# A scan over 2048 steps: where the factor b enters the sum over states

## The chip, the cores and the metric

The kernel runs on the 8 cores of one Trainium2 chip. Each core computes one of 8 sequences (2048 positions x 1024 channels) and no core talks to another. The metric is the device time of the slowest core in microseconds. The kernel before takes 1414.9 us, the median of 3 runs (1413.52 to 1417.52).

## The reference

For each sequence x, with layernorm (ln) over channels:

```
u     = ln(x);  delta = softplus(u @ Wd.T + bd);  a = softplus(a_log) + 1e-4
state[d, n] = exp(-delta[t, d] * a[d, n]) * state[d, n] + delta[t, d] * b[d, n] * u[t, d]     # 16 states n for each channel d
y[t, d]     = sum over n of state[d, n]
x1    = x + ln(y @ Wo.T + bo)
h     = silu(q(ln x1) @ wq(w_gate).T) * (q(ln x1) @ wq(w_up).T);   out = x1 + ln(q(h) @ wq(w_down).T)
```

q rounds each row to 8-bit levels of its own maximum, wq rounds a weight to -1, 0 or 1 times its mean absolute value. The inner width is 4096. The change concerns the recurrence and y. It is linear in b: without b in the recurrence, state n is the old one divided by b[d, n], and y is the sum of b[d, n] times that state.

## The kernel before

Channels lie on the 128 partitions, time along the free axis. The 2048 steps are cut into five stretches ("quarters" q) of 512, 512, 512, 256 and 256 steps (LEN). In each there are 8 channel blocks x 16 states = 128 scans, so 640 scans k in all; four scans make a group u.

The work on scan k runs over four engines:
- GpSimd first multiplies delta*u for each channel block in place in `s_uT` (L848, bf16). For each scan it then makes `s_dun`, delta*u*b in f32, with b as a scalar for each partition (L860). `s_dun` has 3 buffers for stretches of 512 (and 6 halves for 256), so product k waits for scan k-3 (or k-6): function `place`.
- ScalarE makes exp(-delta*a) into `p_ab` in PSUM (L554), two buffers.
- VectorE runs the recurrence as one scan along time (L694): it multiplies by `p_ab`, adds `s_dun`, and writes `s_s` in bf16, 12 buffers. From the second stretch on it starts from the column `s_state`.
- TensorE sums 16 states into `p_y` in PSUM: for each group four matmuls with the identity `s_ident` as the stationary operand (L383).

ScalarE then copies `p_y` out (L563). For each group GpSimd saves the four last columns into `s_state` (L869), lane v. A scan of group u waits for the sums and the saves of group u-3.

Around this, each engine has lanes: generators that issue one step when called. The order in which they are called is written out by hand for each engine as a string of letters (ORDER_PE, ORDER_ACT, ORDER_DVE, ORDER_POOL, ORDER_SP), and each engine runs its order strictly one after the other. On GpSimd: a, LayerNorm of x; b, delta and delta*u; s, the products of the scans; v, the saves; p, weights; c and d, LayerNorms of stage two with the residual; f, the final LayerNorm; w, loads of square matrices.

The feed-forward weights are streamed twice from HBM through 5 staging slots `stg` of 512 KB. The first pass (96 slices) sums absolute values on VectorE (L741) and ScalarE (L590). In the second pass GpSimd scales each slice (lane p, L899), ScalarE takes the sign into `s_tg`, `s_tu` or `s_tq` (L601), and the slot is loaded again. `s_tg` and `s_tu` stay in SBUF; the down weights `s_tq` go back to HBM and are loaded as `s_td` for each chunk of 128 rows after all 96 slices are done. In GpSimd's order the p of the second pass stand between s and v, for example

```
...vpspspspspvpspspspspvpspspspspvpspsp...
```

TensorE's feed-forward (gate and up at L437, down at L472) for 16 chunks begins when the first chunk has passed the scans of the first stretch, the output projection (L402) and two LayerNorms.

Of the kernel before, what the change touches and what calls it, by code (L numbers as in the profile page):

```python
# [7 lines left out]
F32 = mybir.dt.float32  # L8
BF16 = mybir.dt.bfloat16
# [3 lines left out]
ALU = mybir.AluOpType  # L13
# [16 lines left out]
NQ = len(CHUNK)  # L30
FIRST = [sum(CHUNK[:q]) for q in range(NQ)]
LEN = [128 * n for n in CHUNK]
# [88 lines left out]

def place(k):
    q, i = k // 128, k % 128
    if LEN[q] > 256:
        return k % 3, 0, k - 2
    i += 128 * (q - min(j for j in range(NQ) if LEN[j] <= 256))
    return k % 3, 256 * (i // 3 % 2), (k - i - 2 + i % 3 if i < 6 else k - 5)


def build_nc():
    nc = bass.Bass("TRN2", target_bir_lowering=False)

# [21 lines left out]
    with ExitStack() as es:  # L156
        def SB(n, sh, dt):
            return es.enter_context(nc.sbuf_tensor(n, sh, dt))

        def SEM(n):  # L160
            return es.enter_context(nc.semaphore(n))
# [10 lines left out]
        s_uT = SB("s_uT", [128, 2, KC, 512], BF16)  # L172
        s_dl = SB("s_dl", [128, 2, KC, 512], BF16)
        s_s = SB("s_s", [128, 12, 512], BF16)
# [4 lines left out]
        s_t0 = SB("s_t0", [128, 2, D], F32)  # L179
        s_t2 = SB("s_t2", [128, D], BF16)  # L180
        s_q1 = SB("s_q1", [128, D], BF16)
        s_dun = SB("s_dun", [128, 3, 512], F32)
        s_bo = SB("s_bo", [128, D], BF16)
        s_bd = SB("s_bd", [128, KC], F32)
        s_nega = SB("s_nega", [128, KC * NST], F32)
        s_bprm = SB("s_bprm", [128, KC * NST], F32)
        s_ident = SB("s_ident", [128, 128], BF16)
# [18 lines left out]
        with ExitStack() as st:  # L206
            def PS(n, sh, dt):
                return st.enter_context(nc.psum_tensor(n, sh, dt))

            p_ab = PS("p_ab", [128, 2, 512], F32)  # L210
            p_y = PS("p_y", [128, 512], F32)
# [16 lines left out]
        def bank(i):  # L228
# [18 lines left out]
        g_st = [SEM(f"g_st{i}") for i in range(4)]  # L247
        t_lnT, a_lnT, t_q1T, a_q1T = SEM("t_lnT"), SEM("a_lnT"), SEM("t_q1T"), SEM("a_q1T")
        t_b, a_pr, a_sp, g_dl, g_du = SEM("t_b"), SEM("a_pr"), SEM("a_sp"), SEM("g_dl"), SEM("g_du")
        a_exp, g_dun, v_scan, g_sv, t_sum, a_y = (SEM("a_exp"), SEM("g_dun"), SEM("v_scan"), SEM("g_sv"),  # L250
                                                  SEM("t_sum"), SEM("a_y"))
        t_wo, a_wo, g_x1, v_q1 = SEM("t_wo"), SEM("a_wo"), SEM("g_x1"), SEM("v_q1")
        a_p1, v_p1, v_as, t_m, v_m = SEM("a_p1"), SEM("v_p1"), SEM("v_as"), SEM("t_m"), SEM("v_m")
# [90 lines left out]
        def _(h):  # L344
# [31 lines left out]
            def sums():  # L376
                for u in range(NSCAN // 4):
                    h.wait_ge(v_scan, 4 * u + 4)
                    if u % 4 == 0 and u > 0:
                        h.wait_ge(a_y, u // 4)  # L380
                    ln = LEN[u // 32]
                    for n in range(4):
                        i = h.matmul(p_y[:, 0:ln], s_ident[:], s_s[:, (4 * u + n) % 12, 0:ln],  # L383
                                     start=(u % 4 == 0 and n == 0), stop=(u % 4 == 3 and n == 3))
                    i.then_inc(t_sum, 1)
                    yield
# [92 lines left out]
            def ffn():  # L479
                for tc in range(NC):  # L480
                    yield from gate_up(tc, 0)
                    if tc > 0:
                        yield from down(tc - 1)
                    yield from gate_up(tc, 1)
                yield from down(NC - 1)

            lanes = {"a": first_ln(), "b": delta(), "s": sums(), "c": out_proj(), "d": q1_turn(),
                     "p": means(), "g": ffn()}
            h.wait_ge(d_cst, 112)
# [4 lines left out]
        def _(h):  # L494
# [18 lines left out]
            def first_ln():  # L513
                for tc in range(NC):
                    q = QOF[tc]
                    c = tc - FIRST[q]
                    h.wait_ge(t_lnT, tc + 1)
                    if q >= 2:
                        h.wait_ge(g_dun, 128 * (q - 1))
                        h.wait_ge(t_b, 8 * (q - 1))  # L520
                    h.activation(out=s_uT[:, q % 2, :, c * 128:(c + 1) * 128],  # L521
                                 in_=p_lnT[:].rearrange("p (k q) -> p k q", q=128), func=AF.Copy).then_inc(a_lnT, 1)
                    yield
# [103 lines left out]
            def final():  # L627
                for tc in range(NC):
# [3 lines left out]
                    else:  # L632
# [3 lines left out]
                    yield  # L636

            lanes = {"a": first_ln(), "b": delta(), "s": scans(), "y": to_y(), "c": out_proj(), "d": q1_turn(),
                     "p": weights(), "g": silu(), "t": q2_turn(), "f": final()}
            h.wait_ge(d_cst, 112)  # L640
# [12 lines left out]
        def _(h):  # L653
# [29 lines left out]
            def scans():  # L683
                for k in range(NSCAN):
                    q, u = k // 128, k // 4
                    if k % 4 == 0 and u >= 3:
                        h.wait_ge(t_sum, u - 2)
                        h.wait_ge(g_sv, min(u - 2, 32 * (NQ - 1)))
                    if q > 0 and k % 128 == 0:
                        h.wait_ge(g_sv, 32 * q)  # L690
                    h.wait_ge(a_exp, k + 1)
                    h.wait_ge(g_dun, k + 1)
                    b, at, over = place(k)
                    h.tensor_tensor_scan(s_s[:, k % 12, 0:LEN[q]], p_ab[:, k % 2, 0:LEN[q]],  # L694
                                         s_dun[:, b, at:at + LEN[q]],
                                         s_state[:, k % 128:k % 128 + 1] if q > 0 else 0.0,
                                         ALU.mult, ALU.add).then_inc(v_scan, 1)
                    yield
# [91 lines left out]
            def final():  # L790
                for tc in range(NC):
                    h.wait_ge(a_f, tc + 1)
                    stats(3, tc, s_f[:])
                    yield

            lanes = {"a": first_ln(), "s": scans(), "c": second_ln(), "d": third_ln(), "e": quant1(),
                     "p": weights(), "g": hidden(), "f": final()}
            h.memset(s_bo[:], 0.0).then_inc(v_bo, 1)
# [13 lines left out]
        def _(h):  # L812
# [38 lines left out]

            def scans():
                for k in range(NSCAN):
                    q, dc, n = k // 128, k % 128 // 16, k % 16
                    if n == 0:
                        h.wait_ge(g_du, 8 * q + dc + 1)
                    b, at, over = place(k)
                    if over > 0:
                        h.wait_ge(v_scan, over)
                    h.tensor_scalar(s_dun[:, b, at:at + LEN[q]], s_uT[:, q % 2, dc, 0:LEN[q]],  # L860
                                    s_bprm[:, k % 128:k % 128 + 1], 1.0, ALU.mult, ALU.mult).then_inc(g_dun, 1)
                    yield

            def states():
# [48 lines left out]
            def final():  # L913
                for tc in range(NC):
# [5 lines left out]
                    yield  # L920

            lanes = {"a": first_ln(), "b": delta(), "s": scans(), "v": states(), "c": second_ln(), "d": third_ln(),
                     "p": weights(), "w": square(), "f": final()}
            next(lanes["w"])
# [10 lines left out]
def _get_nc():  # L935
    global _NC_CACHE
    if _NC_CACHE is None:
        _NC_CACHE = build_nc()
    return _NC_CACHE
# [40 lines left out]
```

## Time and profile before

| | us |
|---|---|
| median of 3 runs | 1414.9 |
| profiled execution: span of the slowest core (core 0) | 1416.7 |
| the other cores' spans | 1403.5 to 1413.8 |
| TensorE busy | 1025.1 (72%) |
| VectorE busy | 1042.7 (74%) |
| ScalarE busy | 898.1 (63%) |
| GpSimd busy | 771.1 (54%) |

Engines: PE is TensorE, PEld its weight loads, DVE VectorE, ACT ScalarE, POOL GpSimd, SP the queue that issues most DMAs. L860 is line 860 of the kernel. Tiles are named without buffer numbers. A share of the span is a mean over stages in which different engines are loaded, so the stretches are told apart below.

### The profile page before, as it was taken

The numbers are of one execution on the slowest core, as the hardware profiler recorded it, in microseconds if no ns is written. First come the engines' busy times: TensorE is split into PE (matmuls) and PEld (weight loads), VectorE is DVE, ScalarE is ACT, GpSimd is POOL, SyncE is SP. The second block draws the span as 40 slices with busy tenths as digits, with TensorE's granted clock in tenths as the row PEclk, the third lists the DMA queues.
The fourth block names the chain that finished last, engine by engine and source line by source line (L and its number), as shares of the span: only waits on it lengthen the run. The fifth ranks groups of instructions, "written<-read, shape, count | busy, mean of one in ns | idle before, by whom it ended". The sixth has DMA issues, their size and how long they took to land.

```text
span 1416.7 us, 21053 instructions; the slowest of 8 cores (1403.5 to 1416.7 us)
## 1 busy us (share of the span) xinstructions
PE 1025.1 (72%) x5094; PEld 473.7 (33%) x5094; DVE 1042.7 (74%) x1390; ACT 898.1 (63%) x1348; POOL 771.1 (54%) x1116
## 2 busy tenths in 40 slices
PE   0445333231766588989899879899899989989994
PEld 0211000010322144444444434444444444444442
DVE  2468999555768898789999898888677887854221
ACT  0788777787869758855567864656775576533121
POOL 1476654899878765666445566464465643430000
PEclk9967555556878699999999999999999999999997
DMA  8996988799797683525624162474137341422442
GB/s 178 281 279 209 248 269 266 246 281 266 229 276 216 210 187 102 108 50 176 152 87 135 30 157 52 125 174 135 30 120 153 101 131 27 127 93 74 132 134 75
DMA packets 69387, 223.94 MB, mean 158 GB/s; under 512 B 7441, under 2 KB 11921, under 8 KB 69266
## 3 DMA queue, kind: packets, MB, share of 16 engines
q1 hardware_dynamic: 58642, 197.43, 44.8%
q0 software_dynamic: 10624, 25.17, 11.7%
q8 instruction: 43, 0.70, 0.2%
q14 instruction: 78, 0.64, 0.2%
HBM read 218.38 MB, written 20.97 MB: 169 GB/s over the span
## 4 chain that ended last, share of the span: by engine, by line
DVE 27%; PE 26%; issue 16%; POOL 11%; ACT 10%; DMA 8%; DVEq 1%; SPq 1%; POOLq 0%; ACTq 0%
DVE s_s L694 19%; PE p_gu L437 15%; POOL s_dun L860 8%; PE p_dn L472 5%; DMA stg<-wus 3%; ACT p_ab L554 2%; POOL stg L899 2%; DVE s_qs L772 2%; DMA stg<-wgs 1%; DMA s_onesf<-onesf 1%; PE p_y L383 1%; DMA s_td<-tdq 1%; PE p_wo L402 1%; ACT s_sg L615 1%; DVE s_h L768 1%
## 5 line engine op out<-in xcount | busy, mean ns | idle before, releaser
L554 ACT ACTIVATE p_ab<-s_dl,s_nega 128x512 f32<-128x512 bf16 (+1 forms) x640 | 380.2, 601 | 266.2 <-DVE s_s L694 264.3
L694 DVE TENSOR_TENSOR_SCAN s_s<-p_ab,s_state,s_dun 128x512 bf16<-128x512 f32 (+1 forms) x512 | 489.8, 1002 | 73.5 <-POOL s_dun L860 33.7
L860 POOL TENSOR_SCALAR s_dun<-s_uT,s_bprm 128x512 f32<-128x512 bf16 (+1 forms) x640 | 386.1, 608 | 257.1 <-DVE s_s L694 255.2
L383 PE MATMUL p_y<-s_s,s_ident 128*128 128x512 bf16 (+1 forms) x640 | 169.3, 395 | 215.5 <-DVE s_s L694 212.9
L437 PE MATMUL p_gu<-s_tu,s_q1T 128*128 128x512 fp8e4 x1024 | 240.1, 387 | 29.9 <-ACT s_sg L615 19.6
L472 PE MATMUL p_dn<-s_td,s_h 128*128 128x512 fp8e4 x1024 | 235.8, 382 | 6.1 <-ACT s_t L573 3.0
L437 PE MATMUL p_gu<-s_tg,s_q1T 128*128 128x512 fp8e4 x1024 | 231.2, 380 | 4.7 <-ACT s_tu L601 2.9
L694 DVE TENSOR_TENSOR_SCAN s_s<-p_ab,s_dun 128x512 bf16<-128x512 f32 x128 | 149.5, 1207 | 31.6 <-POOL s_dun L860 28.1
L383 PEld LDWEIGHTS p_y<-s_s,s_ident 128*128 128x128 bf16 x640 | 61.3, 105 | 318.8 <-issue 288.5
L768 DVE TENSOR_TENSOR s_h<-s_sg,p_gu 128x512 bf16<-128x512 bf16 x128 | 87.2, 683 | 98.2 <-PE p_gu L437 89.3
L437 PEld LDWEIGHTS p_gu<-s_tu,s_q1T 128*128 128x128 bf16 x1024 | 100.1, 99 | 155.4 <-issue 46.7
L819 POOL TENSOR_TENSOR s_rs<-s_nm,s_const 128x1 f32<-128x1 f32 x64 | 35.7, 557 | 204.9 <-DVE s_nm L674 204.9
L437 PEld LDWEIGHTS p_gu<-s_tg,s_q1T 128*128 128x128 bf16 x1024 | 100.1, 98 | 122.1 <-issue 6.8
L472 PEld LDWEIGHTS p_dn<-s_td,s_h 128*128 128x128 bf16 x1024 | 99.6, 99 | 121.6 <-issue 14.4
L899 POOL TENSOR_SCALAR stg<-stg,s_wsc,s_const 128x1024 f32<-128x1024 f32 x96 | 116.2, 1213 | 9.2 <-DMA stg<-wgs 3.4
L615 ACT ACTIVATE s_sg<-p_gu,s_r1g 128x512 bf16<-128x512 f32 x128 | 79.5, 687 | 34.2 <-PE p_gu L437 33.9
L623 ACT ACTIVATE s_h<-p_t 128x1024 bf16<-128x1024 int16 x64 | 61.3, 1020 | 34.3 <-PE p_t L456 34.3
L869 POOL COPY s_state<-s_s 128x4 bf16<-128x4 bf16 x128 | 24.3, 190 | 104.5 <-DVE s_s L694 103.8
L370 PE MATMUL p_b<-s_uT,s_w 128*128 128x512 bf16 (+1 forms) x320 | 67.8, 366 | 17.2 <-ACT s_uT L521 7.7
L772 DVE TENSOR_REDUCE s_qs<-s_h 128x1 f32<-128x2048 bf16 x32 | 73.1, 2285 | 3.3
L741 DVE TENSOR_REDUCE s_acc<-stg 128x1 f32<-128x1024 f32 x48 | 57.6, 1201 | 21.5 <-DMA stg<-wgs 18.8
L402 PE MATMUL p_wo<-s_w,s_dl 128*128 128x512 bf16 x256 | 65.2, 401 | 5.8 <-ACT s_t L573 3.1
(76 smaller groups left out, 1040.9 us busy)
## 6 DMA issues: line engine op xcount, KB each, us to landing
s_td<-tdq SPq DMA_DIRECT2D x128, 512.0 KB, 4.6
stg<-wgs SPq DMA_DIRECT2D x64, 512.0 KB, 6.9
stg<-wus SPq DMA_DIRECT2D x64, 512.0 KB, 6.0
stg<-wdns SPq DMA_DIRECT2D x64, 512.0 KB, 5.7
s_x<-x SPq DMA_DIRECT2D x32, 512.0 KB, 4.7
s_w<-wdT POOLq DMA_DIRECT2D x4, 2048.0 KB, 20.3
s_w<-woT POOLq DMA_DIRECT2D x4, 2048.0 KB, 19.2
out<-s_x SPq DMA_DIRECT2D x16, 512.0 KB, 4.3
```

The costliest lines, as they stand in the source:

```text
L370: i = h.matmul(p_b[ec % 2][:, 0:LEN[q]], s_w[:, kc, ec * 128:(ec + 1) * 128], s_uT[:, q % 2, kc, 0:LEN[q]], start=(kc == 0), stop=(kc == K ...
L383: i = h.matmul(p_y[:, 0:ln], s_ident[:], s_s[:, (4 * u + n) % 12, 0:ln], start=(u % 4 == 0 and n == 0), stop=(u % 4 == 3 and n == 3))
L402: h.matmul(o, s_dl[:, q % 2, kc, c * 128:(c + 1) * 128], s_w[:, kc, half * 512:(half + 1) * 512], start=(kc == 0), stop=False)
L437: i = h.matmul(bank(j % 5), s_q1T[:, tc % 5, kc, :], wt[:, 4 * grp + j % 4, kc * 512:(kc + 1) * 512], start=(kc == 0), stop=(kc == KC - 1))
L472: i = h.matmul(p_dn[:, half * 512:(half + 1) * 512], hs, s_td[:, n % 4, k4, half * 512:(half + 1) * 512], start=(kc == 0), stop=(kc == 31))
L554: h.activation(out=p_ab[:, k % 2, 0:LEN[q]], in_=s_dl[:, q % 2, dc, 0:LEN[q]], func=AF.Exp, scale=s_nega[:, k % 128:k % 128 + 1]).then_inc ...
L615: h.activation(out=s_sg[:, j, :], in_=bank(j), func=AF.Silu, scale=s_r1g[:, tc:tc + 1]).then_inc(a_si, 1)
L694: h.tensor_tensor_scan(s_s[:, k % 12, 0:LEN[q]], p_ab[:, k % 2, 0:LEN[q]], s_dun[:, b, at:at + LEN[q]], s_state[:, k % 128:k % 128 + 1] if ...
L768: h.tensor_tensor(hs[:, j * 512:(j + 1) * 512], s_sg[:, j, :], bank((4 + j) % 5), ALU.mult).then_inc(v_h, 1)
L772: step(h.tensor_reduce(qs[:, 4 + grp:5 + grp], hs, AX, ALU.max, apply_absolute_value=True))
L860: h.tensor_scalar(s_dun[:, b, at:at + LEN[q]], s_uT[:, q % 2, dc, 0:LEN[q]], s_bprm[:, k % 128:k % 128 + 1], 1.0, ALU.mult, ALU.mult).then ...
L899: h.tensor_scalar(stg[:, i % NSTG, :], stg[:, i % NSTG, :], s_wsc[:, 2 * wi + 1:2 * wi + 2], magic_ap, ALU.mult, ALU.add).then_inc(g_mg, 1)
```

## The change

GpSimd no longer multiplies delta*u by b. The scan reads `s_uT`, delta*u in bf16, as its added operand. GpSimd instead makes for each scan a 128 x 128 matrix diag(b) in bf16: the identity times b for each partition, into a ring of 16, `s_dg`. TensorE's sum takes this matrix as the stationary operand in place of the identity. `place` and `s_dun` are gone. A sum now waits for the four diagonals of its group; a diagonal waits, at each fourth, for the sum that last read its part of the ring. A scan no longer waits for GpSimd's product, but the first of 16 waits for delta*u. ScalarE's write into `s_uT` for a later stretch waits for the scans that read it. The orders of all engines are unchanged: letter s of GpSimd now makes a diagonal.

```diff
@@ TensorE, sums
                     h.wait_ge(v_scan, 4 * u + 4)
+                    h.wait_ge(g_dg, 4 * u + 4)
...
-                        i = h.matmul(p_y[:, 0:ln], s_ident[:], s_s[:, (4 * u + n) % 12, 0:ln],
+                        i = h.matmul(p_y[:, 0:ln], s_dg[:, (4 * u + n) % 16, :], s_s[:, (4 * u + n) % 12, 0:ln],
@@ ScalarE, first_ln
                     if q >= 2:
-                        h.wait_ge(g_dun, 128 * (q - 1))
+                        h.wait_ge(v_scan, 128 * (q - 1))
@@ VectorE, scans
+                    if k % 16 == 0:
+                        h.wait_ge(g_du, 8 * q + k % 128 // 16 + 1)
                     h.wait_ge(a_exp, k + 1)
-                    h.wait_ge(g_dun, k + 1)
-                    b, at, over = place(k)
                     h.tensor_tensor_scan(s_s[:, k % 12, 0:LEN[q]], p_ab[:, k % 2, 0:LEN[q]],
-                                         s_dun[:, b, at:at + LEN[q]],
+                                         s_uT[:, q % 2, k % 128 // 16, 0:LEN[q]],
@@ GpSimd, scans
-                    if n == 0:
-                        h.wait_ge(g_du, 8 * q + dc + 1)
-                    b, at, over = place(k)
-                    if over > 0:
-                        h.wait_ge(v_scan, over)
-                    h.tensor_scalar(s_dun[:, b, at:at + LEN[q]], s_uT[:, q % 2, dc, 0:LEN[q]],
-                                    s_bprm[:, k % 128:k % 128 + 1], 1.0, ALU.mult, ALU.mult).then_inc(g_dun, 1)
+                    if k >= 16 and k % 4 == 0:
+                        h.wait_ge(t_sum, k // 4 - 3)
+                    h.tensor_scalar(s_dg[:, k % 16, :], s_ident[:], s_bprm[:, k % 128:k % 128 + 1], 1.0,
+                                    ALU.mult, ALU.mult).then_inc(g_dg, 1)
```

## Rows read from the trace of the kernel before

**Rows 1.** Spans and mean clock of the cores, the slowest one.
```profile
core 0: 1416.7 us, clock 0.878
```

**Rows 2.** Busy time of each engine by stage, core 0; counts in brackets.
```profile
core 0: us, PE busy (x) PEld busy (x) DVE busy (x) ACT busy (x) POOL busy (x), PEclk, DMA share, GB/s
...
85.00:253.00 168.00, 59.80 (x156) 17.58 (x157) 160.48 (x151) 128.65 (x212) 104.48 (x156) 0.56 0.87 253
253.00:330.00 77.00, 24.05 (x71) 7.18 (x69) 44.16 (x44) 67.35 (x79) 71.75 (x82) 0.59 0.88 260
330.00:470.00 140.00, 76.34 (x332) 32.58 (x332) 97.88 (x124) 112.15 (x131) 118.62 (x131) 0.74 0.83 252
470.00:1248.00 778.00, 692.39 (x3636) 333.86 (x3637) 656.69 (x919) 507.08 (x810) 426.91 (x697) 0.97 0.43 113
```

**Rows 3.** Waits in 85:253 (first), 253:470 (next three), 470:1248: us, times, longest.
```profile
DVE s_s L694 <- POOL s_dun L860: 2.2, 1, 2.2
...
DVE s_s L694 <- POOL s_dun L860: 50.9, 38, 5.5
...
POOL s_state L869 <- DVE s_s L694: 8.9, 15, 1.4
...
POOL s_dun L860 <- DVE s_s L694: 6.3, 7, 2.3
...
DVE s_s L694 <- ACT p_ab L554: 27.1, 29, 3.0
...
DVE s_s L694 <- POOL s_dun L860: 9.7, 11, 2.3
```

**Rows 4.** Groups of instructions by shape, 253 to 470 us: busy, mean ns | idle before.
```profile
L860 POOL TENSOR_SCALAR s_dun<-s_uT,s_bprm 128x512 f32<-128x512 bf16 x80 | 54.7, 687 | 6.4 <-DVE s_s L694 6.3
```

**Rows 5.** Timeline of GpSimd, 299 to 308 us: two saves.
```profile
299.01 0.19 POOL L869 COPY s_state<-s_s 128x4 bf16<-128x4 bf16 x1 [0.28 <-DVE s_s L694]
...
308.01 0.19 POOL L869 COPY s_state<-s_s 128x4 bf16<-128x4 bf16 x1 [0.28 <-DVE s_s L694]
```

**Rows 6.** Short stretches of the second weight pass, columns as in rows 2.
```profile
291.00:309.00 18.00, 3.53 (x9) 0.87 (x8) 9.78 (x8) 15.75 (x19) 17.25 (x22) 0.50 0.97 288
345.00:360.00 15.00, 4.84 (x22) 2.10 (x20) 7.54 (x11) 10.79 (x13) 13.19 (x15) 0.54 1.02 303
...
455.00:470.00 15.00, 3.73 (x8) 0.88 (x8) 12.52 (x18) 12.42 (x16) 12.37 (x16) 0.50 0.97 329
```

**Rows 7.** DMA traffic from 253 to 470 us.
```profile
DMA packets 18166, 55.24 MB, mean 255 GB/s; under 512 B 2021, under 2 KB 5604, under 8 KB 18148
```

**Rows 8.** Groups of instructions by shape, whole span: busy, mean ns | idle before.
```profile
L694 DVE TENSOR_TENSOR_SCAN s_s<-p_ab,s_state,s_dun 128x512 bf16<-128x512 f32 x256 | 310.2, 1265 | 47.6 <-POOL s_dun L860 30.2 <-ACT p_ab L554 16.0
L860 POOL TENSOR_SCALAR s_dun<-s_uT,s_bprm 128x512 f32<-128x512 bf16 x384 | 264.7, 693 | 152.2 <-DVE s_s L694 151.0 <-ACT s_t L542 0.4 <-POOL s_uT L848 0.4
...
L694 DVE TENSOR_TENSOR_SCAN s_s<-p_ab,s_dun 128x512 bf16<-128x512 f32 x128 | 149.5, 1207 | 31.6 <-POOL s_dun L860 28.1 <-ACT p_ab L554 2.1 <-POOL s_state L869 0.8
...
L860 POOL TENSOR_SCALAR s_dun<-s_uT,s_bprm 128x256 f32<-128x256 bf16 x256 | 121.4, 480 | 104.9 <-DVE s_s L694 104.2 <-issue 0.2
...
L768 DVE TENSOR_TENSOR s_h<-s_sg,p_gu 128x512 bf16<-128x512 bf16 x128 | 87.2, 683 | 98.2 <-PE p_gu L437 89.3 <-ACT s_sg L615 8.1
...
L383 PEld LDWEIGHTS p_y<-s_s,s_ident 128*128 128x128 bf16 x640 | 61.3, 105 | 318.8 <-issue 288.5
...
L869 POOL COPY s_state<-s_s 128x4 bf16<-128x4 bf16 x128 | 24.3, 190 | 104.5 <-DVE s_s L694 103.8
L668 DVE BATCH_NORM_STATS2 s_bn<-s_x 128x6 f32<-128x512 f32 x32 | 21.8, 683 | 14.6 <-POOL s_x L881 7.1 <-DMA s_x<-x 6.5 <-POOL s_t L829 1.0
```

**Rows 9.** Timeline of TensorE at 385 us.
```profile
385.10 1.35 PE L437 MATMUL p_gu<-s_tg,s_q1T 128*128 128x512 fp8e4 x5 [2.87 <-ACT s_tu L601]
```

**Rows 10.** Timelines of the weight loads and of TensorE at 495 us.
```profile
495.17 0.56 PEld L383 LDWEIGHTS p_y<-s_s,s_ident 128*128 128x128 bf16 x4 [0.69 <-issue]
...
495.20 1.02 PE L383 MATMUL p_y<-s_s,s_ident 128*128 128x512 bf16 x4 [0.22 <-DVE s_s L694]
```

More of the change, by code:

```diff
@@ L119 @@
 P1A = [sum(on_act(j) for j in range(i)) for i in range(97)]
[L124 to L129, printed above, removed]
 def build_nc():
@@ L181, in build_nc @@
         s_q1 = SB("s_q1", [128, D], BF16)
-        s_dun = SB("s_dun", [128, 3, 512], F32)
+        s_dg = SB("s_dg", [128, 16, 128], BF16)
         s_bo = SB("s_bo", [128, D], BF16)
@@ L249, in build_nc @@
         t_b, a_pr, a_sp, g_dl, g_du = SEM("t_b"), SEM("a_pr"), SEM("a_sp"), SEM("g_dl"), SEM("g_du")
-        a_exp, g_dun, v_scan, g_sv, t_sum, a_y = (SEM("a_exp"), SEM("g_dun"), SEM("v_scan"), SEM("g_sv"),
+        a_exp, g_dg, v_scan, g_sv, t_sum, a_y = (SEM("a_exp"), SEM("g_dg"), SEM("v_scan"), SEM("g_sv"),
                                                   SEM("t_sum"), SEM("a_y"))
@@ L853, in scans @@
                 for k in range(NSCAN):
-                    q, dc, n = k // 128, k % 128 // 16, k % 16
-                    if n == 0:
-                        h.wait_ge(g_du, 8 * q + dc + 1)
-                    b, at, over = place(k)
-                    if over > 0:
-                        h.wait_ge(v_scan, over)
-                    h.tensor_scalar(s_dun[:, b, at:at + LEN[q]], s_uT[:, q % 2, dc, 0:LEN[q]],
-                                    s_bprm[:, k % 128:k % 128 + 1], 1.0, ALU.mult, ALU.mult).then_inc(g_dun, 1)
+                    if k >= 16 and k % 4 == 0:
+                        h.wait_ge(t_sum, k // 4 - 3)
+                    h.tensor_scalar(s_dg[:, k % 16, :], s_ident[:], s_bprm[:, k % 128:k % 128 + 1], 1.0,
+                                    ALU.mult, ALU.mult).then_inc(g_dg, 1)
                     yield
```

## The prediction

> **What bounds the kernel now.** I read the cores first: the slowest, core 0, spans 1416.7 us [rows 1]. That is 1.8 us above the 1414.9 us median of the three runs, so a saving worked out in the profile is taken off the median unchanged. Next the stages [rows 2]. From 85 to 253 us VectorE is busy 160.48 of 168 us: scans of the first quarter and half of the weights' absolute sums. From 253 to 470 us no engine is full but GpSimd is nearest: 71.75 of 77, then 118.62 of 140; VectorE has only 44.16 + 97.88 = 142 of 217. From 470 to 1248 us TensorE (692 of 778) and VectorE (657) share the load and GpSimd has 427.
>
> The waits say what this means for the scans [rows 3]. VectorE stood still for a `s_dun` of GpSimd 2.2 us before 253, 50.9 us between 253 and 470, and 9.7 us in all the rest. So the work that is taken from GpSimd matters in one stage: the second pass over the weights, where lane p scales 96 staged slices between the products. A row between two state saves (v) shows it [rows 5]: from the save at 299.01 to the one at 308.01 GpSimd ran five p, four s and one v, with 0.28 us of idle time. In the middle of that stage it is the pacemaker of slices and scans at once. The end of the stage is a date for everything: TensorE stood 2.87 us at 385.10 for the last quantised slice of the second gate and up group [rows 9], and no down product starts before the 96th slice is quantised.
>
> **What the change removes.** 384 products of 512 columns at 693 ns and 256 of 256 columns at 480 ns [rows 8], 264.7 + 121.4 = 386 us of GpSimd.
>
> **What it adds on GpSimd.** 640 products of 128 columns in bf16. No row shows this one. From below, the 4-column copy at 190 ns; from above the 256-column product at 480 ns. The two product rows give (693 - 480) / 256 = 0.83 ns a column, so 480 - 128 x 0.83 = 373 ns; I take 370, an estimate by those rows. Within 253 to 470 us there are 80 products at 687 ns [rows 4], so 80 x 0.317 = 25 us less for GpSimd (17 with the upper end, 40 with the lower). GpSimd also stops waiting for a scan in front of each product: 6.3 us there. Its 8.9 us for saves stay [rows 3].
>
> **Scans.** They read `s_uT` (bf16) where they read `s_dun` (f32). No row has this scan. The nearest are the multiply of a bf16 tile with a PSUM bank, 683 ns, and the statistics over 512 f32 columns, 683 ns as well [rows 8]: the width of the SBUF operand shows in neither. I cost it at nothing, with both ends kept: one column a cycle like those two (683 ns against 1207), and longer by 58 ns, which is what one more operand, the initial column, costs a scan (1265 against 1207).
>
> **TensorE.** The sums stay 640 matmuls with 640 weight loads; the diagonal takes the place of the identity. New is the wait for four diagonals in front of each sum. Queued behind it are gate, up and down matmuls, and for those wait ScalarE and VectorE. But a group's four products already stood on the way to its sum, through the scans, in the same places of GpSimd's order; now they are shorter and need only a sum four groups back. I cost the wait at 0; if a diagonal were late, the price is what GpSimd has in front of it, at most the 9 us between two saves [rows 5].
>
> The Trainium skill has a rule against this edit (TensorE: Matmul & The Clock Gate, Step-by-step: what each phase is for): weight loads are pulled ahead of running matmuls. An identity could be loaded before the scans end; a diagonal waits for GpSimd. Here the loads already start with the sum: 495.17, with the matmul at 495.20 after a wait for the scan [rows 10]. By the row nothing is lost; by the rule it is a rival below.
>
> **Other waits.** A scan's first of 16 now waits for delta*u itself, as GpSimd's product did; ScalarE's copy into `s_uT` waits for scans instead of products, one scan later, for a quarter that ended long before. Both 0. GpSimd's ring of 16 diagonals waits for sums further back than the ones VectorE waits for: 0. No new DMA is issued. In an order written out by hand, an event that comes earlier makes no other later; so only a longer instruction, a new wait or contention can lose time.
>
> **What is late next.** Five p, four s and a v would take 9.00 - 4 x 0.32 - 0.28 = 7.4 us, 1.49 us a slice. The DMA can't follow: in 291 to 309 us it brought 288 GB/s at a share of 0.97 [rows 6], a slice of 0.524 MB in 1.82 us. So from 253 to 330 us I take 2 us. From 330 to 470 us the mean was 252 GB/s [rows 2], with stretches of 303 and 329 [rows 6] between stalls; the share was 0.83, and the stalls are those where GpSimd reaches a slice late behind products and LayerNorms. Its 140 us at 252 GB/s are 35.3 MB. I let the rate rise halfway to 300, to 275: 128.4 us, 11.5 us less. Over the whole stage 55.24 MB [rows 7] at 288 are 192 us, at 303 182, against 217: the stage can give 0 (the DMA as it is) to 25 or 35 us; ScalarE's 67 + 112 = 179.5 us [rows 2] bar more.
>
> Scan numbers and slices are tied in GpSimd's order, so at the end of the stage the scans stand where they stand now, only earlier, and VectorE may be up to two groups ahead. The shift passes on: after 470 us both loaded engines start earlier with the same work.
>
> **Sum.** 2 + 11.5 from the stage; of the 2.2 us before 253 half, 1; of the 9.7 us after 470 [rows 3] a third, 3.5, because VectorE also waits 27.1 us for the exponentials there and would meet some of them. 18 us: 1414.9 - 18 = 1397 us.
>
> **Rivals.**
> 1. More of it: the DMA runs at 297 GB/s, near its 303, through the whole stage (217 to 186, 31 us) and most waits for `s_dun` go (8 us): 1376 us. For it: VectorE's 75 idle us there. Against: ScalarE has 179.5 us of its own.
> 2. The stage is the DMA's already and GpSimd's freed time turns into waiting for slices: 2 to 3 us, 1412 us. For it: share 0.97 and 1.02 in [rows 6]. Against: 0.83 from 330 to 470.
> 3. Weight loads come into the open: 160 sums with one load of about 105 ns [rows 8] each, 17 us on TensorE; with the gain 1397 + 17 = 1414, no change. Against: the loads in [rows 10] start with the sum already. The Trainium skill's rule above would bring this about.
> 4. Slower: the scan itself gets longer through its new operand. Place: 104 scans before 253 and 454 after 470, where VectorE is on the path. Price at the 58 ns above: 558 x 58 ns = 32 us, 1397 + 32 = 1429. It decides from 18 us / 558 = 32 ns a scan on. Against: the two 683 ns rows.
> 5. The scan drops to one column a cycle: 104 x 0.52 = 54 us of VectorE before 253, of which the loads (253 GB/s against 288) let through 20; after 470 TensorE's 692 of 778 let through up to 86: 1397 - 106 = 1291 us. No row speaks for it.
>
> **Chances.** Forecast 0.57, rival 1 0.17, rival 2 0.14, rival 3 0.03, rival 4 0.07, rival 5 0.02. The time is the forecast's; its own range is 1385 to 1408. The range goes on to rivals 1 and 2: 1374 to 1412. About 0.3% (4.2 us) is what a measurement here tells from no change. Faster: forecast, 1, 5 and a little of 2, 0.77; within: rest of 2, and 3, 0.16; slower: 0.07.
>
> **What would show it.** A diagonal near 370 ns. No wait of VectorE for GpSimd but for saves; scans of 1207 and 1265 ns as now. The 96th p some 13 us earlier, with the DMA share from 330 to 470 up from 0.83, and TensorE's sums waiting for scans, hardly for diagonals. The last scan and the end earlier by the same amount. Wrong would be: slices at the old pace; scans of another length; TensorE idle at the sums' loads; or a stage that ends earlier and an end that doesn't, which would say the time was given back after 470 us.

## The result and the profile after

The changed kernel takes 1401.59 us, the median of 4 runs, against 1416.21 us of the kernel before on the same chip: a ratio of 0.9897 with a 95% interval of 0.9883 to 0.9912, some 14.6 us (12.5 to 16.6). Runs in which one die had a lower clock and the time was longer (here one of the four, 1428.29 us) are left out of the ratios and of the times in the table below. I had forecast 18 us. The sign was right, and so was the relief of the second weight pass. But the two large terms of the sum were both mis-sized, one up and one down, and what came after the pass came mostly from a cause that the forecast doesn't contain: that the sum ended so near is partly luck.

The rows after that answer to [rows 1, 2, 8]. The slowest core's line of the cores:

```profile
core 0: 1399.7 us, clock 0.875
```

The stages of core 0, with the columns of rows 2:

```profile
85.00:253.00 168.00, 60.28 (x154) 17.80 (x158) 159.56 (x151) 128.52 (x212) 68.34 (x154) 0.57 0.78 250
253.00:330.00 77.00, 23.99 (x69) 7.36 (x69) 44.30 (x44) 68.52 (x80) 65.12 (x85) 0.59 0.84 274
330.00:470.00 140.00, 78.50 (x331) 33.48 (x336) 101.48 (x129) 116.23 (x136) 104.82 (x139) 0.73 0.78 247
470.00:1248.00 778.00, 703.18 (x3682) 341.16 (x3716) 654.23 (x927) 507.43 (x808) 330.64 (x690) 0.97 0.40 112
```

The groups by shape over the whole span:

```profile
L687 DVE TENSOR_TENSOR_SCAN s_s<-p_ab,s_state,s_uT 128x512 bf16<-128x512 f32 x256 | 309.9, 1265 | 31.5 <-ACT p_ab L547 29.9 <-POOL s_state L858 0.7
L849 POOL TENSOR_SCALAR s_dg<-s_ident,s_bprm 128x128 bf16<-128x128 bf16 x640 | 232.0, 386 | 72.4 <-PE p_y L376 72.2 <-issue 0.2
L687 DVE TENSOR_TENSOR_SCAN s_s<-p_ab,s_state,s_uT 128x256 bf16<-128x256 f32 x256 | 179.6, 739 | 21.2 <-ACT p_ab L547 17.0 <-POOL s_state L858 0.9 <-issue 0.4
L687 DVE TENSOR_TENSOR_SCAN s_s<-p_ab,s_uT 128x512 bf16<-128x512 f32 x128 | 149.5, 1211 | 29.5 <-ACT p_ab L547 26.4 <-POOL s_uT L841 2.5 <-POOL s_state L858 0.4
...
L376 PEld LDWEIGHTS p_y<-s_s,s_dg 128*128 128x128 bf16 x640 | 61.7, 105 | 302.4 <-issue 271.4
```

The scans last what they lasted (1265 and 1211 ns; 1265 and 1207 in [rows 8]), the weight loads too (105 ns). GpSimd is busy 104.82 us from 330 to 470 us where it was 118.62, and yet the transfers of that stretch read 247 GB/s at a share of 0.78, after 252 at 0.83 [rows 2]. This comparison misleads a little, because the pass now ends before the stretch does. Inside the pass in both kernels, from 330 to 450 us, the median core has 258.5 GB/s after 249.5, and from 253 to 330 us 289 after 270.5.

The waits from 253 to 470 us (us in total, times, longest), as answers to [rows 3]:

```profile
DVE s_s L687 <- ACT p_ab L547: 37.0, 35, 3.6
POOL s_state L858 <- DVE s_s L687: 21.6, 15, 3.8
PE p_y L376 <- POOL s_dg L849: 19.9, 2, 14.4
POOL stg L888 <- DMA stg<-wdns: 9.9, 10, 2.6
...
POOL stg L888 <- DMA stg<-wus: 6.3, 7, 1.7
POOL stg L888 <- DMA stg<-wgs: 5.6, 9, 1.1
```

VectorE's 50.9 us of waiting for GpSimd's products are gone, but 37.0 us of waiting for ScalarE's exponentials stand in their place (1.6 us before). GpSimd's freed time became waiting for scans (21.6 us, 8.9 before) and for slices (9.9 + 6.3 + 5.6 = 21.8 us, 8.7 before). GpSimd's timeline answers to [rows 5]: from save to save 7.81 us, where it was 9.00.

```profile
297.02 0.18 POOL L858 COPY s_state<-s_s 128x4 bf16<-128x4 bf16 x1
...
304.83 0.19 POOL L858 COPY s_state<-s_s 128x4 bf16<-128x4 bf16 x1 [0.36 <-DVE s_s L687]
```

Where the gain arises is seen from dates, read from the traces as the median over the eight cores: the start of the last scaled slice (96th p), of scan 384 (the first of 256 columns), of the last scan, and the end. The kernel before has 467.4, 852, 1240.6 and 1409.6 us. The table gives each kernel's shift against these, and the ratio to the runs of before with its 95% interval. The dates come from one execution of each kernel; over the runs behind the ratios the median core's end differs by 1.3 to 6.9 us within one kernel, so a difference of a microsecond or two between dates is not shown.

| kernel | time us | ratio | 96th p | scan 384 | last scan | end |
|---|---|---|---|---|---|---|
| changed kernel | 1401.43 | 0.9897 [0.9883, 0.9912] | -8.0 | -11.5 | -16.1 | -15.5 |
| e1_pad | 1405.39 | 0.9931 [0.9911, 0.9952] | -5.5 | -8.5 | -12.6 | -10.9 |
| e2_short | 1410.83 | 0.9946 [0.9914, 0.9979] | -8.1 | -11.0 | -7.7 | -7.6 |
| e3_nodiag | 1402.77 | 0.9901 [0.9883, 0.9919] | -7.9 | -8.5 | -13.2 | -11.2 |
| e4_half_after | 1393.54 | 0.9838 [0.9809, 0.9867] | -17.6 | -22.1 | -24.9 | -24.7 |
| e5_half_before | 1412.58 | 0.9981 [0.9970, 0.9992] | -4.6 | -4.7 | -5.3 | -5.8 |
| e6_swap_before | 1411.50 | 0.9964 [0.9951, 0.9977] | -1.6 | -2.5 | -7.2 | -7.2 |
| e7_second_wait | 1409.07 | 0.9950 [0.9933, 0.9968] | -7.4 | -8.7 | -7.8 | -8.4 |
| e8_sum_order | 1401.56 | 0.9897 [0.9877, 0.9917] | -9.2 | -13.4 | -16.2 | -15.9 |
| e9_orders | 1400.06 | 0.9883 [0.9859, 0.9907] | -9.1 | -13.4 | -17.1 | -17.1 |
| e10_half_exp | 1400.86 | 0.9876 [0.9855, 0.9897] | -12.6 | -15.3 | -19.6 | -18.8 |
| e11_pairs | 1393.84 | 0.9836 [0.9821, 0.9851] | -9.0 | -12.0 | -24.1 | -23.1 |
| e12_pairs_orders | 1391.84 | 0.9823 [0.9806, 0.9840] | -8.6 | -14.0 | -28.1 | -27.3 |

Of the changed kernel's 16.1 us at the last scan, 1.5 stand before 253 us (the shift of scan 96), 6.5 come in the second weight pass, and 8.1 after it. I had forecast 1, 13.5 and 3.5.

The dates of single slices, read in the same way, say where in the pass the gain lies. The start of the 42nd p moves from 327.4 to 321.6 us (5.8 earlier), of the 61st from 367.8 to 359.4 (8.4), of the 96th by 8.0. So the gain arises before 368 us, most of it before 330, and the last 35 slices take what they took: 99.6 us before, 100.1 after.

### The profile page after: what moved, and what is told of

It is laid out like the page before. It is cut to its first block, busy times and chain, and to the rows that moved or that the text cites. A ratio compares the mean times of both kernels' runs of the same rounds, so it can differ in the third digit from the quotient of the medians.

```text
span 1399.7 us, 20047 instructions; the slowest of 8 cores (1384.1 to 1399.7 us)
## 1 busy us (share of the span) xinstructions
PE 1029.3 (74%) x5049; PEld 477.1 (34%) x5094; DVE 1036.6 (74%) x1390; ACT 897.9 (64%) x1348; POOL 613.7 (44%) x1116
## 3 DMA queue, kind: packets, MB, share of 16 engines
q0 software_dynamic: 10624, 25.17, 10.9%
## 4 chain that ended last, share of the span: by engine, by line
PE 36%; DVE 27%; issue 15%; ACT 12%; DMA 7%; POOL 2%; DVEq 1%; SPq 0%; ACTq 0%; POOLq 0%
PE p_gu L430 18%; DVE s_s L687 17%; PE p_dn L465 10%; ACT p_ab L547 4%; PE p_y L376 3%; DMA stg<-wus 2%; PE p_wo L395 2%; DVE s_qs L765 2%; DMA stg<-wgs 2%; ACT s_sg L608 2%; PE p_b L362 2%; DMA s_onesf<-onesf 1%; PE p_t L449 1%; DVE s_acc L734 1%; DVE s_h L761 1%
## 5 line engine op out<-in xcount | busy, mean ns | idle before, releaser
L687 DVE TENSOR_TENSOR_SCAN s_s<-p_ab,s_state,s_uT 128x512 bf16<-128x512 f32 (+1 forms) x512 | 489.5, 1002 | 52.7 <-ACT p_ab L547 46.9
L376 PE MATMUL p_y<-s_s,s_dg 128*128 128x512 bf16 (+1 forms) x609 | 162.3, 393 | 204.2 <-DVE s_s L687 180.7
L849 POOL TENSOR_SCALAR s_dg<-s_ident,s_bprm 128x128 bf16<-128x128 bf16 x640 | 232.0, 386 | 72.4 <-PE p_y L376 72.2
L465 PE MATMUL p_dn<-s_td,s_h 128*128 128x512 fp8e4 x1024 | 240.1, 388 | 2.9 <-ACT s_t L566 1.8
L687 DVE TENSOR_TENSOR_SCAN s_s<-p_ab,s_uT 128x512 bf16<-128x512 f32 x128 | 149.5, 1211 | 29.5 <-ACT p_ab L547 26.4
L376 PEld LDWEIGHTS p_y<-s_s,s_dg 128*128 128x128 bf16 x640 | 61.7, 105 | 302.4 <-issue 271.4
L430 PEld LDWEIGHTS p_gu<-s_tg,s_q1T 128*128 128x128 bf16 x1024 | 100.1, 98 | 122.1 <-issue 6.8
L362 PE MATMUL p_b<-s_uT,s_w 128*128 128x512 bf16 (+1 forms) x316 | 71.4, 382 | 16.4 <-ACT s_uT L514 7.9
```

What stands on the lines that cost most here:

```text
L362: i = h.matmul(p_b[ec % 2][:, 0:LEN[q]], s_w[:, kc, ec * 128:(ec + 1) * 128], s_uT[:, q % 2, kc, 0:LEN[q]], start=(kc == 0), stop=(kc == K ...
L376: i = h.matmul(p_y[:, 0:ln], s_dg[:, (4 * u + n) % 16, :], s_s[:, (4 * u + n) % 12, 0:ln], start=(u % 4 == 0 and n == 0), stop=(u % 4 == 3 ...
L430: i = h.matmul(bank(j % 5), s_q1T[:, tc % 5, kc, :], wt[:, 4 * grp + j % 4, kc * 512:(kc + 1) * 512], start=(kc == 0), stop=(kc == KC - 1))
L465: i = h.matmul(p_dn[:, half * 512:(half + 1) * 512], hs, s_td[:, n % 4, k4, half * 512:(half + 1) * 512], start=(kc == 0), stop=(kc == 31))
L849: h.tensor_scalar(s_dg[:, k % 16, :], s_ident[:], s_bprm[:, k % 128:k % 128 + 1], 1.0, ALU.mult, ALU.mult).then_inc(g_dg, 1)
```

## Experiments: what the second weight pass gave

Two causes were to be told apart first: GpSimd's shorter work (A), and the scan that no longer waits for a product (B).

**e1_pad**: the changed kernel with GpSimd's time put back.

```
+   if k < 384:
+       h.tensor_scalar(s_pad[:, k % 16, :], s_ident[:, 0:84], s_bprm[:, k % 128:k % 128 + 1], 1.0, ALU.mult, ALU.mult)
    h.tensor_scalar(s_dg[:, k % 16, :], s_ident[:], ...)
```

> The changed kernel, with one more GpSimd instruction of 84 columns behind each of the first 384 diagonals, so that a scan costs GpSimd about 0.69 us again as the old product did; scans still don't wait for GpSimd. Theory A (the gain is GpSimd's shorter time in the second weight pass): the gain goes, 1410 to 1417 us, the last scaled slice back near 474 us. Theory B (the gain is that scans no longer wait for a product of their own): the time stays near the changed kernel, 1400 to 1405.

**e2_short**: the kernel before with the time taken out, and the wait for each product left in.

```
- h.tensor_scalar(s_dun[:, b, at:at + LEN[q]], s_uT[:, q % 2, dc, 0:LEN[q]], ...)
+ h.tensor_scalar(s_dun[:, b, at:at + 128], s_uT[:, q % 2, dc, 0:128], ...)
```

> The kernel before, with GpSimd's product cut to its first 128 columns (the rest of the scan's operand is left at zero), so that it costs GpSimd about 0.37 us, while each scan still waits for its product and 3 buffers stay. Theory A (GpSimd's time): near the changed kernel, 1400 to 1406 us, last scaled slice near 466. Theory B (the freed wait): as before, 1411 to 1417.

Neither cause alone gives the whole: by the ratios, 9.8 us for the freed scan and 7.6 us for the shorter work, where the change gives 14.6; both times fell between what A and B had given. The dates say more than the times. In the weight pass the shorter work alone does all that the change does (96th p -8.1 against -8.0), so A suffices there; but the freed scan alone, with GpSimd's time put back, gives -5.5. The two overlap, and neither is the one cause of the pass. After the pass the freed scan goes on gaining (from -5.5 to -12.6) while the shorter work doesn't (-8.1 to -7.7). So B has a part of its own after 470 us, which the experiments e6 and e7 explain. e2_short loses 3.3 us of its lead between scan 384 and the last; I did not trace that.

**e4_half_after** and **e5_half_before**: the changed kernel and the one before with each slice of the second pass loaded by half, alternately the left and the right one.

```
+ lo, hi = (0, 1024) if i < 96 else (0, 512) if i // NSTG % 2 else (512, 1024)
+ h.dma_start(out=stg[:, i % NSTG, lo:hi], in_=d_w[wi][j][:, lo:hi])...
```

> The changed kernel with half the bytes of each slice in the second weight pass (the other half of the slot keeps what it held, so the weights are wrong). If the DMA is what is late next in that stage: the last scaled slice 20 us or more before 465 us, 1370 to 1385 us in all. If ScalarE's order or the saves hold the stage (the rival): the last slice at most 6 us earlier, 1394 to 1402.

> The kernel before with half the bytes of each slice in the second weight pass, as in the run on the changed kernel. If GpSimd is the pacemaker there: the last scaled slice at most 8 us before 474 us, 1405 to 1415 us. If the DMA was the pacemaker already: 15 us or more earlier, 1385 to 1400.

Stages of e4_half_after, core 0:

```profile
253.00:330.00 77.00, 23.14 (x68) 7.10 (x68) 48.12 (x51) 71.74 (x84) 70.54 (x90) 0.59 0.53 154
330.00:470.00 140.00, 82.99 (x364) 35.60 (x370) 109.78 (x131) 119.21 (x144) 103.33 (x148) 0.78 0.53 163
```

Half the bytes bring the pass of the kernel before 4.6 us forward, and that of the changed kernel 9.6 us beyond its own 8.0. So the change made the transfers more of a holder than they were, although their share was only 0.84 and 0.78. The further gain was smaller than I expected, between the 20 us of my theory and the 6 of its rival: with the transfers at 0.53 the pass still lasts to 449.8 us, so something else holds it there too.

**e3_nodiag**: no diagonals at all.

```
- h.wait_ge(g_dg, 4 * u + 4)
- i = h.matmul(p_y[:, 0:ln], s_dg[:, (4 * u + n) % 16, :], s_s[...], ...)
+ i = h.matmul(p_y[:, 0:ln], s_ident[:], s_s[...], ...)
- h.tensor_scalar(s_dg[:, k % 16, :], s_ident[:], ...)
```

> The changed kernel without any diagonal: the sums take the identity as the kernel before did, and wait for scans alone; b is left out of the computation. GpSimd loses 640 products of about 370 ns, 31 us of them beside the second weight pass, and the sums their second wait. Theory S (that pass is now held by the transfers and by ScalarE, not by GpSimd): the last scaled slice comes at most 2 us earlier than in the changed kernel, the time is 1397 to 1402 us. Rival G (GpSimd still sets the pace and my term of 11.5 us was missed because the diagonals take up what was freed): the last scaled slice comes 5 to 10 us earlier, 1391 to 1396 us.

Stages of e3_nodiag and its waits for slices, core 0, 253 to 470 us:

```profile
253.00:330.00 77.00, 23.52 (x66) 7.35 (x68) 42.82 (x43) 67.57 (x79) 53.29 (x52) 0.57 0.86 276
330.00:470.00 140.00, 76.06 (x331) 32.88 (x336) 103.55 (x130) 116.17 (x137) 84.14 (x83) 0.73 0.77 247
```

```profile
DVE s_s L686 <- ACT p_ab L546: 42.1, 36, 4.0
...
POOL stg L883 <- DMA stg<-wdns: 16.7, 14, 2.2
POOL stg L883 <- DMA stg<-wgs: 15.2, 13, 3.9
POOL stg L883 <- DMA stg<-wus: 10.2, 15, 1.3
```

GpSimd has another 11.8 + 20.7 us less to do and the last slice comes at the same time (-7.9): its waits for slices went from 21.8 to 42.1 us and the rate stayed at 247 GB/s. So the diagonals cost nothing any more, the sums' wait for them included (the 19.9 us above are gone here): rival G falls. This run says what does not hold the pass; what does is asked by e4_half_after and e10_half_exp. The time, 1402.77 us, is just above the 1397 to 1402 I gave, and over all runs the median core ends 2 us later than in the changed kernel (1396.2 against 1394.1); why less work should end later I did not trace.

**e10_half_exp**: half of ScalarE's exponential beside the pass.

```
+ w = 256 if 104 <= k < 188 else LEN[q]
- h.activation(out=p_ab[:, k % 2, 0:LEN[q]], in_=s_dl[:, q % 2, dc, 0:LEN[q]], func=AF.Exp, ...)
+ h.activation(out=p_ab[:, k % 2, 0:w], in_=s_dl[:, q % 2, dc, 0:w], func=AF.Exp, ...)
```

> The changed kernel with the exponentials of scans 104 to 187, those beside the second weight pass, cut from 512 to 256 columns; the scans read what stands in the other half. ScalarE loses 84 times some 0.21 us, 18 us of its 185 us in that stage. Theory S: ScalarE, which takes slices and exponentials in one order, is one of the two limits left there, so the last scaled slice comes 3 to 8 us earlier than in the changed kernel and VectorE's waits for exponentials (34 us in 253 to 450 us) fall by a third or more; time 1393 to 1398 us. Rival (the transfers alone hold it): the last scaled slice within 1.5 us, 1399 to 1403 us.

Stages of e10_half_exp, core 0:

```profile
253.00:330.00 77.00, 24.54 (x69) 7.44 (x69) 44.08 (x44) 62.45 (x80) 66.26 (x86) 0.57 0.89 283
330.00:470.00 140.00, 79.43 (x342) 34.00 (x348) 106.45 (x133) 110.19 (x142) 105.34 (x143) 0.74 0.79 255
```

The last slice comes 4.6 us before that of the changed kernel and the rates rise to 283 and 255 GB/s, so ScalarE, which frees the staging slots in the order in which it also makes the exponentials, was another holder of the pass. VectorE's wait for exponentials fell only from 37.0 to 32.8 us, not by a third. Over all runs the median core ends 3.5 us earlier than in the changed kernel, but the time of the slowest core shows nothing that the intervals can tell apart (0.9876 against 0.9897): for the time this run is inconclusive, and it missed the 1393 to 1398 us I gave.

One stretch stays unexplained. The last 35 slices take 100.1 us in the changed kernel, 100.3 without diagonals, 95.7 with half the bytes and 97.0 with half the exponentials. No run shows what holds them. On core 0 with half the bytes GpSimd waits less for slices there (3.3 us after 11.3, from 360 to 465 us) and longer for scans at its saves (24.7 after 16.3), which may point to VectorE's order; that is not tested.

## Experiments: what the rest of the kernel gave

The trace has a pattern I had not looked for. In the 256-column scans VectorE and ScalarE run in a loop: an exponential fills one of two banks, the scan reads it, its end frees the bank. How long after the end of its exponential does a scan start? Two pairs from the timelines, of the kernel before and of the changed one:

```profile
1052.29 0.48 ACT L554 ACTIVATE p_ab<-s_dl,s_nega 128x256 f32<-128x256 bf16 x1 [0.62 <-DVE s_s L694]
...
1052.93 0.75 DVE L694 TENSOR_TENSOR_SCAN s_s<-p_ab,s_state,s_dun 128x256 bf16<-128x256 f32 x1
```

```profile
1037.46 0.48 ACT L547 ACTIVATE p_ab<-s_dl,s_nega 128x256 f32<-128x256 bf16 x1 [0.55 <-DVE s_s L687]
...
1038.04 0.75 DVE L687 TENSOR_TENSOR_SCAN s_s<-p_ab,s_state,s_uT 128x256 bf16<-128x256 f32 x1
```

Before: the exponential ends at 1052.77, the scan starts at 1052.93. After: 1037.94 and 1038.04. Over the trace of core 0 the lag is 171 ns in the median before (172 of the 256 scans follow their exponential so closely) and 102 ns after (175). The scan before had two waits, for the exponential and then for the product; after, it has one. (In both kernels the first scan of each group also waits, ahead of these, for sums and saves, and in the changed one the first of 16 for delta*u.) From start to start, each pair of scans took 666 + 826 ns before and 666 + 760 after, though the scan itself lasts 739 ns in both; a scan's record begins before the last one's ends. Two runs test whether the wait itself is the price.

**e6_swap_before** and **e7_second_wait**:

```
  the kernel before:                    the changed kernel:
- h.wait_ge(a_exp, k + 1)                 h.wait_ge(a_exp, k + 1)
- h.wait_ge(g_dun, k + 1)               + if u >= 3:
+ h.wait_ge(g_dun, k + 1)               +     h.wait_ge(g_dg, k - 11)
+ h.wait_ge(a_exp, k + 1)                 h.tensor_tensor_scan(...)
```

> The kernel before, with the scan's two waits in the other order: first the one for the product of GpSimd, then the one for ScalarE's exponential. Nothing else differs. Theory W (the price of a second wait): in the kernel before a scan that ScalarE's exponential releases starts 170 ns after its end, in the changed kernel, whose scan has one wait, 102 ns after it; the 68 ns are the wait that stands behind the one that blocks. 172 of 256 scans of 256 columns were released so, 28 of 256 of 512 columns after the first quarter. By W the lag falls to 102 ns here too, pairs of 256-column scans follow each other every 666 and 760 ns in place of 666 and 826, the last scan is 5 to 9 us earlier and the time is 1408 to 1412 us; the dates up to the last scaled slice hardly move (within 1.5 us). Rival R (the changed kernel gains after the second weight pass because its scans no longer wait for GpSimd's place in its order, behind LayerNorms and sums of delta): here that tie is as it was, and the time stays at 1416 to 1418 us with a lag of 170 ns.

> The changed kernel, with a second wait behind the scan's wait for the exponential: for a diagonal that sums already waited for have used, so it never blocks. Theory W: the lag from the exponential's end to the scan it releases goes from 102 back to 170 ns, 256-column scans follow every 666 and 826 ns, the last scan comes 5 to 9 us later than in the changed kernel, the date of the last scaled slice within 1.5 us; time 1407 to 1411 us. Rival R (the tie to GpSimd's order was the cost): the wait costs nothing, 1400 to 1403 us.

The same six scans that follow each other, in VectorE's timeline of the kernel before, the changed kernel, e6_swap_before and e7_second_wait:

```profile
1042.27 4.38 DVE L694 TENSOR_TENSOR_SCAN s_s<-p_ab,s_state,s_dun 128x256 bf16<-128x256 f32 x6 [1.65 <-ACT p_ab L554]
```

```profile
1027.65 4.24 DVE L687 TENSOR_TENSOR_SCAN s_s<-p_ab,s_state,s_uT 128x256 bf16<-128x256 f32 x6 [0.95 <-ACT p_ab L547]
```

```profile
1033.77 4.24 DVE L694 TENSOR_TENSOR_SCAN s_s<-p_ab,s_state,s_dun 128x256 bf16<-128x256 f32 x6 [1.64 <-ACT p_ab L554]
```

```profile
1029.79 4.38 DVE L689 TENSOR_TENSOR_SCAN s_s<-p_ab,s_state,s_uT 128x256 bf16<-128x256 f32 x6 [1.64 <-ACT p_ab L547]
```

The length follows the wait and neither the tile nor the product. With two waits and the blocking one first, six scans take 4.38 us and the lag is 171 to 172 ns; with one wait, or with the blocking one last, 4.24 us and 102 to 103 ns. Two swapped lines in the kernel before are worth 5.1 us by the ratio, with the last scan 7.2 us earlier and the 96th p only 1.6. One wait that never blocks, put behind the scan's wait, costs the changed kernel 7.5 us by the ratios (0.9950 against 0.9897, intervals apart) and takes 8.3 us from the last scan but 0.6 from the 96th p. The shifts of e6_swap_before and e7_second_wait add up to the change's own: -1.6 - 7.4 = -9.0 at the 96th p (-8.0 measured) and -7.2 - 7.8 = -15.0 at the last scan (-16.1). So of the 8.1 us that the change gave after the weight pass 5.6 (e6_swap_before) to 7.7 (e7_second_wait) are the price of a second wait; rival R, the scan's tie to GpSimd's order, has at most the rest.

The Trainium skill (Perfetto Trace Analysis, Identifying Dependency Chains) says that an instruction waiting on several engines may have extra event instructions inserted ahead of it with the additional conditions. The traces agree, and show the step: each wait of VectorE is an instruction of its own. These are the rows of the scan's two waits before (L691 for the exponential, L692 for the product) and of its one wait after (L686), core 0:

```profile
L691 DVEq EVENT_SEMAPHORE  x640: 21/21/21, 81.6 to 1246.2; - x160
L692 DVEq EVENT_SEMAPHORE  x640: 21/21/21, 85.0 to 1246.3; - x160
```

```profile
L686 DVEq EVENT_SEMAPHORE  x640: 21/21/21, 83.8 to 1230.6; - x160
```

By their starts in the scans that follow closely (median of core 0), the wait for the exponential starts 37 ns after the exponential's end, the second wait 69 ns after the first, the scan 66 ns after that: 172 ns in all. In the changed kernel it is 36 and 66 ns. The price is the second step.

**e8_sum_order** and **e9_orders**: the change had also given a second wait to each sum on TensorE.

```
  e8:                              e9 also:
- h.wait_ge(v_scan, 4 * u + 4)     a_y ahead of v_scan (sums), a_exp ahead of t_sum (copy of p_y),
  h.wait_ge(g_dg, 4 * u + 4)       v_h ahead of t_g (silu), t_td and a_si ahead of t_u (gate x up)
+ h.wait_ge(v_scan, 4 * u + 4)
```

> The changed kernel, with the two waits of each sum over states in the other order: first for the four diagonals, then for the four scans. In the changed kernel a sum that a scan releases starts 252 ns after the scan's end, in the kernel before 147 ns after it. Theory W: the lag is 147 ns again in the sums that a scan releases (56 of 160 on one core); where TensorE is the bound this is 105 ns each, at most 6 us by those 56 and up to 17 us by all 160, but a part of them stands before 330 us or behind other work; I expect 2 to 5 us, 1396 to 1400 us. Rival (TensorE's lag has another cause: the diagonal as a stationary operand, whose weights it must load after the wait): lag 252 ns as in the changed kernel, time 1400 to 1403 us.

> The changed kernel with the wait that mostly comes last put last in four places: the sums (diagonals, the copy of the bank, then scans), ScalarE's copy of a sum (exponentials, then the sum), ScalarE's silu (the bank's product, then the gate matmul) and VectorE's product of gate and up (silu, then the up matmul). No instruction is added or taken. Theory W: besides the sums' 105 ns, the product of gate and up, whose wait ended with TensorE 24 times in 950 to 1200 us on core 0, loses some 68 ns each time it is released by TensorE, and the last 170 us of the kernel, where gate, silu and product follow each other with no scans beside them, get shorter; 3 to 8 us less than the changed kernel, 1393 to 1398 us. Rival: the waits were no part of the path, 1400 to 1403 us.

The lag is what theory W says: sums released by a scan start 147 ns after its end in the kernel before, 252 in the changed one and 147 again in e8_sum_order (medians over some 50 to 85 of the 160 sums of a core). So the second wait costs TensorE 105 ns, for the same weight loads of the same diagonals. But undoing it was worth nothing: the last scan stands at -16.2 (-16.1), the time at 1401.56 us. Both expectations of a gain were misses: TensorE lost nothing that the end waits for, as my prediction had it for the sum's wait. The likely reason, which no run isolates, is that a sum has time until the scan three groups later needs its buffer. Of e9_orders the intervals show no gain over the changed kernel either.

**e11_pairs** and **e12_pairs_orders**: if the loop through ScalarE is the path, fewer turns of it must pay.

```
+ def bank_of(k):
+     return (k % 2, 0) if k < 384 else (k // 2 % 2, 256 * (k % 2))
  exponential k (k >= 384, even): waits for scans up to k - 3; k + 1 follows at once in ScalarE's order
  scan k (k >= 384, even):  h.wait_ge(a_exp, k + 2); scan k + 1 waits for nothing of ScalarE
```

> The changed kernel, with ScalarE's exponentials of the 256-column scans written in pairs, two into the halves of one bank, in place of one a bank; the second of each pair is moved up right behind the first in ScalarE's order, and a pair of scans waits once, for both. In the changed kernel two such scans take 666 + 760 ns where each waits for the exponential of its own bank. If the loop scan, exponential, scan is what makes the 760, the pair takes some 1332 ns, the lag of 102 ns goes from nearly all these scans, and the last scan comes 3 to 8 us earlier: 1394 to 1399 us. Rival (TensorE, busy 703 of 778 us in that stage, is the bound and VectorE's gain turns into waits for banks and sums): 1399 to 1403 us.

> The pairs of exponentials together with the wait that mostly comes last put last in the sums, in ScalarE's copy of a sum, in the silu and in the product of gate and up. By itself the second moved the time by less than 2 us. If the two add up: 1393 to 1398 us, 1 to 2 us less than the pairs alone; if TensorE is the bound, 1398 to 1402 us.

The same six scans in VectorE's timeline of e11_pairs:

```profile
1017.67 3.96 DVE L712 TENSOR_TENSOR_SCAN s_s<-p_ab,s_state,s_uT 128x256 bf16<-128x256 f32 x6 [0.94 <-ACT p_ab L568]
```

4.24 became 3.96 us. The last scan comes 8.0 us before that of the changed kernel, and the time is 1393.84 us, a ratio of 0.9836 against 0.9897 with intervals that don't touch. This beats both kernels. The edit also takes the wait for the exponential off every second scan; how much of the 8.0 us is fewer turns and how much fewer waits is not separated. With the orders of e9_orders as well the time is 1391.84 us, a little below what I gave; over all runs the median core ends 2.1 us earlier still, but the runs overlap and the ratios (0.9823 and 0.9836) can't be told apart.

## Why the prediction was right, and which terms were off

- **A diagonal of 370 ns**: 369 in the median, 386 in the mean. **The scans' length**: unchanged, so rivals 4 and 5 had no ground. **The place of the scans**: when the 96th p starts, 188 scans had started on the median core before and 189 after, so scan numbers and slices are tied in GpSimd's order as I said, and VectorE was not two groups ahead.
- **The term of 11.5 us (330 to 470 us) was too large, the 2 us before it too small.** The step of the first was "I let the rate rise halfway to 300, to 275". From 330 to 450 us the median core's rate rose from 249.5 to 258.5. The step of the second was that the transfers can't follow before 330 us; there the rate rose from 270.5 to 289. At the 42nd slice, near 327 us, 5.8 us stand, where I had 3 at 330 us; the rest of the pass adds 2.2, where I had 11.5. The whole pass gave 6.5 us where I had 13.5. I took its stalls before as GpSimd's lateness alone. With GpSimd quicker, the slots' way round (load, scale, sign, load) is held in part by the transfers and by ScalarE: half the bytes give 9.6 us, 18 us less of exponentials 4.6, and 32 us less of GpSimd nothing (e4, e10, e3). What holds the last 35 slices stays open. Rival 2 had this mechanism; its price was too low because the first part of the gain was real (a pass from save to save of 7.81 instead of 9.00 us).
- **What was late next**: I named the transfers and ScalarE's 179.5 us as a bar, but not the form it took. VectorE's freed 50.9 us became 37.0 of waiting for exponentials, which stand behind signs in ScalarE's order, and those wait for slices.
- **The term of 3.5 us after 470 us was too small**: 8.1 measured. I took it from VectorE's waits for products (9.7 us), the only thing in [rows 3] that names them. The removed wait had a price of its own, 69 ns on each scan that ScalarE releases, and none of the rows that I had read names it: the idle time goes to the exponential that came last. By e6 and e7 it is 5 to 7.5 us of the time. That this unforeseen gain made up for most of what the pass fell short was luck. I had counted the wait that the change adds and what it removes in work, not that a wait costs an issue step.
- **TensorE's new wait at 0, and rival 3**: the wait shows as 19.9 us in two places, and the lag of the sums grew by 105 ns, yet e3_nodiag with the identity and no wait is not faster. The longer of the two, 14.4 us at 337 us, is more than the 9 us that I gave as the most. But the same sum stood for 17.7 us in the kernel before, for a scan that waited for its product, so the tie was old, as I had argued. The Trainium skill's rule (TensorE: Matmul & The Clock Gate, Step-by-step: what each phase is for), by which weight loads are pulled ahead of running matmuls, gave the identity no advantage here: e3_nodiag takes 1402.77 us against 1401.43.
- **The sum**: 18 us forecast, because 7 us too much and 4.6 us too little stood in it; the median core's last scan moved by 16.1 us, the slowest core's time by 14.6. Rival 1 needed 297 GB/s through the whole pass and falls with 258.5 and 289.

## What to carry to other kernels

Count the waits in front of an instruction as well as its work: where an instruction is released by the engine that is next in a tight loop, put the wait that comes last at the end of the list, or need only one. Here it paid only on the engine that the loop runs through; the same saving on TensorE's sums was worth nothing. And when a pacemaker is relieved, price the next one by what its own order makes it do (here ScalarE's signs and exponentials and a ring of five slots), not by the rate that the transfers reached in their best stretch.

## What the hardware showed that I had not expected

- A second wait behind the one that blocks costs 69 ns on VectorE (171 against 102 ns from the releasing exponential to the scan) and 105 ns on TensorE (252 against 147 ns from the scan to the sum). Ahead of the blocking one it costs nothing that the traces show (e6_swap_before, e8_sum_order).
- The length of a diagonal on GpSimd varies. Its group in the changed kernel (ns at least, median, most):

```profile
L849 POOL TENSOR_SCALAR s_dg<-s_ident,s_bprm x640: 358/369/1103, 83.6 to 1206.0; 128x128 bf16<-128x128 bf16 x160
```

  On core 0, 36 of 640 last over 420 ns. In 26 of them the next instruction starts some 350 ns later all the same, so the records overlap and the pace is not lower. The three that mostly ran beside VectorE's requantising of 2048 bf16 columns (L780) took 798, 811 and 1103 ns, while of the 52 with no VectorE instruction beside them all but one took 358 to 373. Three cases are few; no run here tested it.
